# Outputs of both head groups gathered in one full tile per query half, with one output projection in place of two

## The diff under test

The divided outputs of each group go to a tile `gathered`, one per query half, in which a block of 32 columns holds the four heads of 8 columns of both groups, without gaps. After the second group it is transposed once into `on`, now one tile per half. The projection weights lie in the same order in 128 full rows, so that one product takes the place of two, and they are not zeroed first. A projection takes one pair in place of two. In the tail, the four products of the first group go.

```diff
...
     def after(self, ins):
         self.mark(ins)
         self.wait()
+
+
+def gather(nc, ends, turned, recip, gathered, gp):
+
+
+    used = turned.rearrange("p (n r) -> p n r", r=32)[:, :, 0:2 * W9].rearrange("p n (s r) -> p n s r", r=W9)
+    ends.after(nc.vector.reciprocal(recip, used[:, :, :, D]))
+    blocks = turned.shape[1] // 32
+    ends.mark(nc.vector.tensor_tensor(gathered[:, :, gp, :, :], used[:, :, :, 0:D],
+                                      recip.rearrange("p n (s o) -> p n s o", o=1).broadcast_to([P, blocks, 2, D]), ALU.mult))
 
 
 LAG = 2
...
 
         s["ctx"] = ctx
         for name in ("x_first", "x_second", "x_rest", "cn_zeroed", "cn_in", "zeroed", "made", "stored00", "stored01", "stored02",
-                     "stored03", "stored10", "stored11", "wo_in", "w1_in", "wo_zero", "ext_kept"):
+                     "stored03", "stored10", "stored11", "wo_in", "w1_in", "ext_kept"):
             s[name] = ctx.enter_context(nc.semaphore(name))
         s["staged"] = [[ctx.enter_context(nc.semaphore(f"staged{n}{gp}")) for gp in range(2)] for n in range(2)]
         with ExitStack() as ctx0:
...
                 "b_col0": sb0("b_col0", [P, 2]), "b_col1": sb0("b_col1", [P, 2]),
                 "bv0": sb0("bv0", [P, HT, C]), "bv1": sb0("bv1", [P, HT, C]),
                 "fc_t": sb0("fc_t", [P, FC, P]), "proj_t": sb0("proj_t", [P, FC, C]),
-                "wo_x": sb0("wo_x", [P, 2, C]), "wo_x1": sb0("wo_x1", [P, 2, C]),
+                "wo_x": sb0("wo_x", [P, C]), "wo_x1": sb0("wo_x1", [P, C]),
                 "head_of": sb0("head_of", [P, KN], BF16),
-                "on": [sb0(f"on{e}", [P, HALF]) for e in range(4)],
+                "on": [sb0(f"on{hf}", [P, HALF]) for hf in range(2)],
+                "gathered": [sb0(f"gathered{hf}", [P, HALF // 32, 2, 2, D]) for hf in range(2)],
                 "xs1": sb0("xs1", [P, BT, C]),
                 "norms1": sb0("norms1", [2 * KN, 2 * B]),
                 "early": [sb0(f"early{n}", [P, 2, 2, HALF], F32R) for n in range(2)],
...
                     pool.affine_select(out=s["head_of"][:, 0:H], in_=s["head_of"][:, 0:H], compare_op=ALU.not_equal, fill=1.0,
                                        base=-d, pattern=[[-D, H]], channel_multiplier=1).then_inc(headed, 1)
                     pool.wait_ge(headed, d + 2)
-                pool.memset(s["wo_x1"][:, :, :], 0.0)
-                pool.memset(s["wo_x"][:, :, :], 0.0).then_inc(s["wo_zero"], 1)
                 pool.memset(s["cn"]["w3"][:, :], 0.0).then_inc(s["cn_zeroed"], 1)
                 for n in range(2):
                     for s2 in range(2):
...
             fill("v0", b + 1, 0, 1)
             fill("v0", b + 1, 1, 2)
         if 0 < b < B:
-            fill("mix", b - 1, 1, 3, 4)
+            fill("mix", b - 1, 1, 4)
         if b < B:
             for f in range(FC):
                 fill("fc", b, (0, f), 5 + f)
...
             fill("v1", b - 1, 0, 24)
             fill("xt", b - 1, 1, 25)
         if b < B:
-            fill("mix", b, 0, 26, 27)
+            fill("mix", b, 0, 27)
         if 0 < b < B:
             fill("norm", b - 1, 0, 28)
             fill("q", b - 1, 1, 29)
...
 
                 keep_last(sp, s, [s["stored02"], s["stored03"]])
                 load_pair(sp, s, 0, 0, 1, staged[1])
-                sp.wait_ge(s["wo_zero"], 1)
                 for name, slots, wait in (("L0_attn_w_out", s["wo_x"], s["wo_in"]), ("L1_attn_Wo", s["wo_x1"], s["w1_in"])):
-                    by_slot = a[name].rearrange("(g s j d) c -> s j d g c", g=2, s=2, j=G)
-                    for s2 in range(2):
-                        for j in range(G):
-                            at = 32 * j + W9 * s2
-                            sp.dma_start(slots[at:at + D, :, :], by_slot[s2, j]).then_inc(wait, 16)
+                    by_slot = a[name].rearrange("(u j d) c -> j u d c", u=4, j=G)
+                    for j in range(G):
+                        sp.dma_start(slots[32 * j:32 * j + 32, :], by_slot[j]).then_inc(wait, 16)
                 for n, name in enumerate(("L0_attn_b_out", "L1_attn_bo")):
                     sp.dma_start(s["bo"][:, n, :], a[name].rearrange("(o c) -> o c", o=1).broadcast_to([P, C])).then_inc(s["wo_in"], 16)
                 for n, name in enumerate("qkv"):
...
 
                 def end(e):
                     t = turn[e % 2]
-                    used = t[:, :].rearrange("p (n r) -> p n r", r=32)[:, :, 0:2 * W9].rearrange("p n (s r) -> p n s r", r=W9)
+                    gp, hf = divmod(e % ENDS, 2)
                     dve.wait_ge(pv_done, STEP_END * e + STEP_END)
                     if e == 0:
                         dve.wait_ge(s["stored01"], 64)
                     nc.vector.transpose(t[:, :], o_ps[:, :]).then_inc(o_free, 1)
                     dve.wait_ge(o_free, e + 1)
-                    ends.after(nc.vector.reciprocal(recip[:, :, :], used[:, :, :, D]))
-                    ends.after(nc.vector.tensor_tensor(
-                        used, used, recip[:, :, :].rearrange("p n (s o) -> p n s o", o=1).broadcast_to([P, HALF // 32, 2, W9]), ALU.mult))
-                    nc.vector.transpose(on[e % ENDS][:, :], t[:, :]).then_inc(on_rdy, 1)
+                    gather(nc, ends, t[:, :], recip[:, :, :], s["gathered"][hf][:, :, :, :, :], gp)
+                    if gp == 1:
+                        ends.wait()
+                        nc.vector.transpose(on[hf][:, :], s["gathered"][hf][:, :, :, :, :].rearrange("p n g s d -> p (n g s d)")).then_inc(on_rdy, 1)
 
                 def spike_op(b, hf, k):
                     y = s["y"][:, tiles(b, hf), :]
...
 
                 def extra(b, r):
                     if b == 0 and r == 9:
-                        dve.wait_ge(s["wo_in"], 16 * 10)
-                        nc.vector.tensor_scalar_mul(s["wo_x"][:, :, :], s["wo_x"][:, :, :], GATE_SCALE)
+                        dve.wait_ge(s["wo_in"], 16 * (G + 2))
+                        nc.vector.tensor_scalar_mul(s["wo_x"][:, :], s["wo_x"][:, :], GATE_SCALE)
                         nc.vector.tensor_scalar_mul(s["bo"][:, 0, :], s["bo"][:, 0, :], GATE_SCALE).then_inc(scaled_w, 1)
                     if b == 0 and r == 13:
-                        dve.wait_ge(s["w1_in"], 16 * (2 * G + 6))
-                        nc.vector.tensor_scalar_mul(s["wo_x1"][:, :, :], s["wo_x1"][:, :, :], 0.5)
+                        dve.wait_ge(s["w1_in"], 16 * (G + 6))
+                        nc.vector.tensor_scalar_mul(s["wo_x1"][:, :], s["wo_x1"][:, :], 0.5)
                         nc.vector.tensor_scalar_mul(s["bo"][:, 1, :], s["bo"][:, 1, :], 0.5)
                         nc.vector.tensor_scalar_mul(s["w1"][:, 0, :], s["w1"][:, 0, :], SCALE)
                         nc.vector.tensor_scalar_mul(s["b_col1"][:, 0:1], s["b_col1"][:, 0:1], SCALE).then_inc(scaled_w, 1)
...
                         for t in range(HT):
                             ins = by_columns(nc, side_tiles[:, t, :], s["y"][:, BT * b + HT * hf + t, :], s["w0"][:, 2, :])
                     elif kind == "mix":
-                        pe.wait_ge(on_rdy, ENDS * b + 2 + hf + 1)
-                        for t in (2 * piece, 2 * piece + 1):
-                            for gp in range(2):
-                                ins = by_columns(nc, side_tiles[:, t, :], on[2 * gp + hf][:, t * P:(t + 1) * P],
-                                                 s["wo_x"][:, gp, :], start=gp == 0, stop=gp == 1)
+                        pe.wait_ge(on_rdy, 2 * b + hf + 1)
+                        for t in range(HT):
+                            ins = by_columns(nc, side_tiles[:, t, :], on[hf][:, t * P:(t + 1) * P], s["wo_x"][:, :])
                     elif kind == "xt":
                         pe.wait_ge(xs1_rdy, 2 * b + hf + 1)
                         for t in range(HT):
...
                 pe.wait_ge(s["cn_in"], 16 * COUPLING_LOADS)
                 first_layer(0, 0)
                 for t in range(HT):
-                    for gp in range(2):
-                        ins = nc.tensor.matmul(pb[:, 1, t * C:(t + 1) * C], on[2 * gp + 1][:, t * P:(t + 1) * P],
-                                               s["wo_x"][:, gp, :], start=gp == 0, stop=gp == 1)
+                    ins = nc.tensor.matmul(pb[:, 1, t * C:(t + 1) * C], on[1][:, t * P:(t + 1) * P], s["wo_x"][:, :],
+                                           start=True, stop=True)
                 ins.then_inc(side_ps, 1)
                 turn_in(0)
                 first_layer(0, 1)
...
             fills.append((kind, batch, hf, [per // 2 * b + at for at in pairs]))
 
         if 0 < b < B:
-            fill("mix", b - 1, 1, 3, 4)
+            fill("mix", b - 1, 1, 4)
         if b < B:
             fill("z", b, 0, 6)
             fill("z", b, 1, 7)
-            fill("mix", b, 0, 14, 15)
+            fill("mix", b, 0, 15)
     return fills
 
 
...
 
                 def settle(e):
                     t = turn[e % 2]
```

(33 more changed lines are left out.)

## What the kernel has to compute

```python
def _L0_attn_ref(x, ...):
    ...
    attn = softmax(scores, axis=-1)
    out = jnp.einsum('bhqk,bhkd->bhqd', attn, v)
    out = jnp.transpose(out, (0, 2, 1, 3)).reshape(B, T, C)
    out = out @ w_out + b_out
    return residual + out

x = L0_attn_x
xn = _layernorm(x, axis=-1)
s = _L0_attn_ref(xn, ...)
g = _silu(_L0_ffn_ref(xn, L0_ffn_W_fc, L0_ffn_W_proj))
x = x + s * g
xn = _layernorm(x, axis=-1)
s = _L1_attn_ref(xn, ...)      # causal, its scores shifted by position
g = _silu(_L1_ffn_ref(xn, ...))
x = x + s * g
return x
```

## The kernel as it stood

| | |
|---|---|
| time, median of 3 runs | 917.85 us (917.49 to 920.62) |
| profiled execution: own time / span | 918.43 us / 916.5 us |
| ScalarE (ACT) busy | 830.1 us, 91% |
| TensorE (PE) busy | 796.1 us, 87% |
| VectorE (DVE) busy | 406.5 us, 44% |
| GpSimd (POOL) busy | 208.5 us, 23% |
| exponentials of the first attention (L973) | 512, busy 474.1 us, idle ahead of them 9.5 us |
| exponentials of the second attention (L1843) | 288, busy 270.0 us, idle ahead of them 23.8 us |

### One profiled run, no edit

One profiled execution on the slowest core, in us unless ns is written; L12 is line 12 of the kernel. 1 busy time (PEld: TensorE's weight loads), 2 busy tenths in 40 slices (PEclk: granted clock), 3 DMA queues, 4 the chain that ended last, 5 costly groups with the idle time before them and its releaser, 6 DMA issues. The chain is left out here.

```text
span 916.5 us, 23114 instructions
## 1 busy us (share of the span) xinstructions
PE 796.1 (87%) x9838; PEld 320.2 (35%) x9838; DVE 406.5 (44%) x878; ACT 830.1 (91%) x919; POOL 208.5 (23%) x261
## 2 busy tenths in 40 slices
PE   4849999899999999998999988856888888878977
PEld 2412434234343443433334433212333333333423
DVE  7821255443757446484545777880121121121122
ACT  7759999999999999999999956646999999999996
POOL 2201110130202212021211202002234334324333
PEclk9969999999999999999999999985999999999999
DMA  6882020200301202103000043010112022022000
GB/s 181 283 278 37 2 75 3 75 2 2 98 25 28 95 1 75 48 2 120 2 1 25 24 121 136 0 46 1 29 47 86 10 78 86 1 86 86 2 13 25
DMA packets 32048, 53.51 MB, mean 58 GB/s; under 512 B 5576, under 2 KB 16456, under 8 KB 31944
## 3 DMA queue, kind: packets, MB, share of 16 engines
q1 hardware_dynamic: 31944, 52.02, 18.0%
HBM read 31.29 MB, written 20.71 MB: 57 GB/s over the span
## 5 line engine op out<-in xcount | busy, mean ns | idle before, releaser
L973 ACT ACTIVATE a_probs<-a_sc 128x1024 f32<-128x1024 f32 x512 | 474.1, 1032 | 9.5 <-PE a_sc L1172 9.2
L1843 ACT ACTIVATE a_probs<-a_sc 128x1024 f32<-128x1024 f32 x288 | 270.0, 1041 | 23.8 <-PE a_sc L1995 17.2
L1187 PE MATMUL a_o<-a_probs,vt 128*18 128x256 f32 (+1 forms) x3072 | 271.6, 457 | 0.0
L2030 PE MATMUL a_o<-a_probs,vt 128*18 128x256 f32 (+3 forms) x1856 | 154.6, 442 | 0.9
L1172 PE MATMUL a_sc<-q_st,k_st 32*128 32x512 f32 x1024 | 131.0, 500 | 23.3 <-ACT a_probs L973 17.9
L1989 PE MATMUL a_sc<-q_st,k_st 32*128 32x512 f32 (+3 forms) x768 | 79.3, 428 | 56.8 <-ACT a_probs L1843 45.5
L1869 POOL TENSOR_SCALAR_AFFINE_SELECT a_probs<-a_probs 128x512 f32<-128x512 f32 x128 | 80.6, 648 | 194.7 <-ACT a_probs L1843 194.7
L1187 PEld LDWEIGHTS a_o<-a_probs,vt 128*18 128x18 f32 x3072 | 65.2, 97 | 143.2 <-issue 102.9
L1172 PEld LDWEIGHTS a_sc<-q_st,k_st 32*128 32x128 f32 x1024 | 50.4, 183 | 137.7 <-ACT a_probs L973 128.3
L1000 POOL TENSOR_TENSOR early<-early 128x512 f32<-128x512 f32 x32 | 38.3, 1198 | 179.2 <-DVE early L1110 179.2
L1902 DVE STREAM_TRANSPOSE a_turn<-a_o 128x512 f32<-128x512 f32 x15 | 10.8, 717 | 152.5 <-PE a_o L2030 152.5
(11 more groups left out here) (242 smaller groups left out, 754.9 us busy)
## 6 DMA issues: line engine op xcount, KB each, us to landing
q_st<-q_hl SPq DMA_DIRECT2D x48, 256.0 KB
k_st<-k_hl SPq DMA_DIRECT2D x48, 256.0 KB
q_hl<-parts SPq DMA_DIRECT2D x12, 512.0 KB, 4.3
k_hl<-parts SPq DMA_DIRECT2D x12, 512.0 KB, 4.7
q_hl<-early SPq DMA_DIRECT2D x4, 512.0 KB, 4.8
k_hl<-early SPq DMA_DIRECT2D x4, 512.0 KB, 5.2
out_dram<-x SPq DMA_DIRECT2D x7, 256.0 KB, 3.9
x<-in_L_attn_x_dram SPq DMA_DIRECT2D x3, 512.0 KB, 5.9
```

What stands on the lines that cost most here:

```text
L973: nc.scalar.activation(probs[t % RING][:, 2 * pair:2 * pair + 2, :], scores[unit % SLOTS][:, :, :], ACT.Exp).then_inc(expd, 1)
L1187: ins = nc.tensor.matmul(o_ps[32 * h:32 * h + 2 * W9, c0:c1], vt[b % 2][:, kt, gp, h, W9 * gs:W9 * gs + 2 * W9], probs[t % RING][:, h, c0: ...
L1843: nc.scalar.activation(probs[t % RING][:, 2 * pair:2 * pair + 2, :], scores[unit % SLOTS][:, :, :], ACT.Exp).then_inc(expd, 1)
L2030: ins = nc.tensor.matmul(o_ps[32 * h:32 * h + 2 * W9, q0:q0 + w], vt[b % 2][:, kt, gp, h, W9 * gs:W9 * gs + 2 * W9], probs[t % RING][:, h, ...
```

## On the chip

Change in run time: -0.36%.

| | before | after |
|---|---|---|
| first comparison, medians | 918.48 us (14 runs) | 915.56 us (14 runs, 912.86 to 918.46) |
| ratio after / before | | 0.9964 (95% interval 0.9950 to 0.9978) |
| second comparison, medians | 919.19 us (29 runs) | 916.53 us (12 runs) |
| its ratio | | 0.9978 (0.9964 to 0.9992) |
| profiled execution: own time / span | 918.43 / 916.5 us | 914.30 / 912.6 us |

By the two ratios the kernel is 2.0 to 3.3 us faster (0.0022 and 0.0036 of 918 us). TensorE's busy time fell by 15 us and VectorE's by 11.5 us, so most of what went was off the path.

A forecast was written before the change was run, and what follows sets the result against it. ScalarE's exponentials were taken to pace both attentions, and TensorE to lead between them. 917.85 - 0.8 (second attention) - 1.2 (between the attentions) = 915.85 us, say 915.9, range 913.6 to 918.6.

The forecast's parts named there:

- The middle stage's projection: Between the attentions, where TensorE leads: half of the last half's 2.50 us projection goes, 1.2 us taken whole.
- the projection's 2.50 us: Between the attentions: the last half's projection runs 2.50 us ahead of the transposes and the next first layer.
- The attentions: ScalarE's exponentials set the pace: first attention gives nothing, second 0.8 us, a tenth of what four batches lose.
- the pair that keeps its piece: First attention: the pair still holding a projection piece is as full as before, so nothing is gained there.
- The 9.5 us: First attention: its 512 exponentials took 474.1 us and were kept waiting 9.5 us in all.
- Transposes, loads, memsets and the tail: Weight loads and memsets on no path shown, tail products under VectorE's work, transposes beside TensorE's nearly all off-path: 0 us.
- The clock: Start of second attention, granted 0.50: 5 us more at half clock ends near 918.4 us; slower by over 0.5%: 0.03.
- a start of 917.85 us: Whole kernel: the time before the change from which the forecast subtracted 0.8 and 1.2 us.

The follow-up runs named there:

- idle products: Kernel before plus 13 unread TensorE products between middle stage and second attention: 919.76 us, ratio 1.0004; the same added to the changed kernel: 916.72 us, ratio 0.9965.

## Review

### Why the prediction was right

The prediction was 915.9 us, 2.0 us under before, in a range of 913.6 to 918.6; measured were 915.56 us in the first comparison and 916.53 us in a second. The main cause of the gain is TensorE's shorter projections: with all their products put back into the changed kernel and nothing else, it took 918.8 us, beside 918.2 us for the kernel before (ratio 1.0002, 0.9989 to 1.0015). The largest single part is the one projection that stands between the attentions. One piece of evidence below is a least-squares fit of the time over 199 executions of ten kernels. Its terms are which parts of the change a kernel has, whether idle products were added to it, and the mean granted clock of the execution.

- **The middle stage's projection, predicted at 1.2 us: right in mechanism, by the traces a little too large.** TensorE leads there, with ScalarE waiting for the transposes behind the projection. The stage fell from 69.3 to 68.4 us, 0.9 us. The prediction took half of the projection's 2.50 us; these had in part run at half clock (granted 0.77 over them). At full clock eight products took 1.95 us and four took 1.05, and with the same four products put back the stage grew by the same 0.90 us. The kernel before with this projection alone halved had the same 68.4 us as the changed kernel and took 918.0 us beside 919.2. The fit puts the part at 1.25 +- 0.13 us (1.43 +- 0.15 without the executions with idle products), more than the 0.9 us of the traces. A second stretch at half clock in this stage, worth 1.4 us (70.7 in place of 69.3 us), stood in three of the five profiles with the longer projection and in none of the six with the shorter. If the longer projection brings it on, that could be the rest; eleven profiles do not show it.
- **The attentions, predicted at 0.8 us: right in size, wrong in place.** All of it had been given to the second attention and none to the first, on the ground that the pair that keeps its piece is as full as before. But the other pair is emptied, and in eleven profiles the exponentials of just that pair take 0.05 to 0.10 us less with the new projection. That adds up to 0.45 us in the first attention and 0.4 us in the second. No idle time shows it, since successive exponentials overlap by 0.1 us or more in the record, and TensorE's late scores only shrink the overlap. ScalarE's busy time over the first attention was 476.20 to 476.21 us in all six profiles of kernels with the old projection work there, changed kernels among them, and 475.68 to 475.81 us in the five without. The fit gives 1.08 +- 0.16 us for both attentions (0.80 +- 0.20 without the executions with idle products); the changed kernel with this work put back took 0.7 us more than the one beside it. So 14 projections shed 12 us of TensorE work and returned about 0.9 us. The 9.5 us for which the exponentials of the first attention were said to be kept waiting are no room to gain either: 7.7 us of them stand before the very first one.
- **Transposes, loads, memsets and the tail, predicted at zero: right.** VectorE's busy time fell by 11.5 us, yet the changed kernel with only TensorE's products put back was no faster than the kernel before; by the fit, all that it still spared gives 0.1 +- 0.2 us. In the tail, from the last exponential to the end, both profiles have 9.6 us.
- **The clock, named as the way to a slower result: a real effect, but nothing ties it to the change.** Between the two profiles it went in the change's favour: from 630 to 640 us the granted clock was 0.94 after and 0.56 before, and the second attention took 281.2 us against 283.9. The stretch at half clock ahead of and in this attention lasted 27.3 us in the profile of the kernel before and 20.5 us in the other six without idle products, among them the kernel before with only its middle projection halved, whose attentions are unchanged. And the changed kernel profiled a second time took 283.0 us there, that half-changed kernel 285.8. The medians of the first comparison were 2.9 us apart and those of the second 2.7. Of these the traces account for 1.8 us at equal clock (0.9 and 0.9), and the fit for 2.4. The rest is not explained by a part of the change; the mean granted clock of the first 14 changed runs, 0.9734 against 0.9723 for before, would be worth 0.5 us. With the middle projection put back alone the changed kernel took 918.6 us, more than its part explains, at the lowest mean clock of all kernels (0.9705). That the prediction came within 0.7 us of both medians is in part luck: it took 2.0 us from a start of 917.85 us, and the comparisons showed 2.9 and 2.7 us from 918.48 and 919.19.

The Trainium skill, in "TensorE: Matmul & The Clock Gate", Part 1, says that the gate is set by how busy TensorE has been recently and has two levels, 1.2 and 2.4 GHz. The traces agree at the start of the second attention: the granted clock is 0.50 there, after TensorE stood idle for 10.8 us, and 1.00 once its pairs are full.

The products and loads of the projection take the same time in both kernels (273 and 110 ns each), though in the kernel before the weights were other than zero in 64 of the 128 rows and in the kernel after in all. So half as many products do the work, and none of them became dearer. The same page, under "LDWEIGHTS (loading the stationary operand)", has the time of a weight load follow its columns and not its rows. The trace of before agrees nearly: a load of 128 columns takes 181 ns with 32 rows (the scores) and 192 ns with 128 (the middle stage's projection), and one of 32 columns with 128 rows takes 110 ns.

### What to carry to other kernels

Work taken from an engine pays in full only in the stage which that engine leads: four products less in a stage of 69 us gave as much (0.9 us in the traces) as 224 narrower ones less inside the attentions, where ScalarE leads. Look for a short copy of a loop's work that sits alone between two large stages. When a gain is some tenths of a per cent and the clock moves between executions, compare stage by stage across several kernels and put the mean granted clock beside each time; a pair of profiles can show a difference of 2 us that is nobody's. Within a stage, compare the stretches that ran at full clock in every profile: batches of 70 us repeated to 0.05 us there, and a part of 0.1 us could be read.

### What the runs showed of the hardware

- 0.001 of mean granted clock goes with 0.48 us of this kernel's time; most of the spread of one kernel's executions (916.4 to 922.2 us for the kernel before) goes with it.
- The changed kernel's middle stage took 66.6 us in the one profile (with idle products) whose granted clock was 1.00 over all of it, and 68.3 to 68.4 us where it was 0.98: 1.7 to 1.8 us for the short fall at its start, more than the projection itself was worth. A short fall inside a batch of the second attention cost 1.3 to 1.6 us (71.79 in place of 70.41 us in one), although ScalarE leads there.
- Products on an otherwise idle TensorE held the granted clock at 0.94 over the 16 us ahead of the second attention, yet the clock fell 2 us before its first exponential, for 13.7 us, and the kernel gained nothing (919.8 us against 918.9). Stretches at half clock also appeared where TensorE is well used. The kernel before with its middle projection halved shows one within its second attention:

```profile
717.00:722.00 5.00, 5.00 (x44) 1.70 (x40) 0.26 (x1) 3.60 (x5) 2.45 (x4) 0.66 0.01 3
```

TensorE counts as busy for all five microseconds there, at a granted clock of 0.66, while ScalarE works 3.60 of 5: a clock that has fallen reads as a fully busy engine.
